# Sink attention: pieces and units in two phases, four score banks, and four of eight heads exponentiated by ScalarE straight from PSUM

## The diff under test

The interleaving is given up. `SLOT` becomes steps 12 to 23, so all 12 pieces come first (steps 0 to 11), then the 8 units in consecutive steps and their trailing steps. The banks are dealt out anew: pieces rotate over three banks, the transposed rotary pieces over two, the scores over two pairs, and the output of the second sequence has a bank of its own. A unit's scores wait for the unit two before.

Within a unit the negated peak is formed (minimum with the negated sinks). ScalarE exponentiates four heads, one 128-column instruction each, straight from their score bank, with the negated peak as bias and the row sum accumulated on the way. VectorE moves only the other four heads to SBUF; ScalarE exponentiates them there in one instruction, and VectorE sums only these. The factor 0.125, before an argument of the exponential, goes into two scaled tables of cosines and sines for q, made at the start of the sublayer. The preparation for the later sublayer moves from steps 14 to 18 to steps 6 to 10 on ScalarE, and from steps 16 to 19 to 13 to 16 on GpSimd.

```diff
--- before.py
+++ after.py
@@ -1957,7 +1957,7 @@
 
 
 
-    nc, HD = core.nc, 64
+    nc, HD, SCALE = core.nc, 64, 0.125
     w = core.weights("L2a")
     proj = {n: w[n].rearrange("p (k n) -> p k n", k=KD) for n in "qkv"}
     wo = w["o"].rearrange("p (m n) -> p m n", m=16)
@@ -1967,9 +1967,9 @@
     ROPES = [n for n in range(NP) if KINDS[n % NK] != "v"]
     NR = len(ROPES)
     LAG_X = 3
-    SLOT = [6, 7, 9, 10, 12, 13, 14, 15, 16, 17, 18, 19]
     LAG_T, LAG_O, LAG_Y = 2, 3, 4
-    STEPS = 20
+    SLOT = list(range(NP, NP + NU + LAG_Y))
+    STEPS = NP + NU + LAG_Y
     SM = 3
     block = core.sublayer()
     sem = lambda n: core.sem(f"L2a_{n}")
@@ -1979,21 +1979,21 @@
     raw, cos_part, sin_part, turned_in = (carve(2, 512) for _ in range(4))
     qT, kT, v = carve(2, 16, P), carve(2, 4, P), carve(2, 512)
     sm, pT, oT = carve(SM, 2, 512), carve(2, 512), carve(2, 512)
-    peak, sinks, sink_part, total = carve(2, 8), carve(32), carve(2, 8), carve(2, 8)
-    p_bank, x_bank, s_bank, t_bank, o_bank, y_bank = (
-        core.bank[0], core.bank[1], core.bank[2:4], core.bank[4:6], core.bank[6], core.bank[7])
-
-
-    piece_bank = lambda n: t_bank[1] if n % 2 == 1 and n < SLOT[LAG_T] else p_bank
-
-    sinks_done = sem("sinks_done")
+    peak_neg, sinks_neg, sink_part, total = carve(2, 8), carve(32), carve(2, 8), carve(2, 8)
+    tables = {"k": (core.constant("cos2"), core.constant("sin2")), "q": (s["xn"][:, B, 0:32], s["xn"][:, B, 32:64])}
+
+    s_banks, t_bank, o_bank, y_bank = (core.bank[0:2], core.bank[2:4]), core.bank[4:6], core.bank[6], (core.bank[7], core.bank[0])
+    piece_bank = lambda n: core.bank[2 + n % 3]
+    x_banks = core.bank[5:7]
+
+    tables_done = sem("tables_done")
     piece_made, piece_done, parts_done, roped = sem("piece_made"), sem("piece_done"), sem("parts_done"), sem("roped")
     rope_turned, rope_done = sem("rope_turned"), sem("rope_done")
     scores_made, peaks, peak_done, moved = sem("scores_made"), sem("peaks"), sem("peak_done"), sem("moved")
-    exp_done, summed, total_done, total_inv, p_done = (
-        sem("exp_done"), sem("summed"), sem("total_done"), sem("total_inv"), sem("p_done"))
-    p_turned, pT_done, o_made, oT_done, y_made, y_read, bias_added = (
-        sem("p_turned"), sem("pT_done"), sem("o_made"), sem("oT_done"), sem("y_made"), sem("y_read"), sem("bias_added"))
+    heads_done, exp_done, summed, total_done, total_inv, p_done = (
+        sem("heads_done"), sem("exp_done"), sem("summed"), sem("total_done"), sem("total_inv"), sem("p_done"))
+    p_turned, pT_done, o_made, oT_done, y_made, bias_added = (
+        sem("p_turned"), sem("pT_done"), sem("o_made"), sem("oT_done"), sem("y_made"), sem("bias_added"))
     n_vector, n_gpsimd, n_tensor, n_scalar = normalise(core, s)
     fours = lambda a: a.rearrange("p (m d) -> p m d", m=4)
 
@@ -2019,8 +2019,8 @@
                 p8 = sm[:, u % SM, :, :].rearrange("p e (m d) -> p (e m) d", m=4)
                 nc.gpsimd.tensor_tensor(p8, p8, total[:, u % 2, :].unsqueeze(2).to_broadcast([P, 8, P]),
                                         ALU.mult).then_inc(p_done, 1)
-            if step >= 16:
-                core.ahead["L2f"].rest(pool, step - 16)
+            if NP < step <= NP + 4:
+                core.ahead["L2f"].rest(pool, step - NP - 1)
 
     @block.tensor
     def _(pe):
@@ -2031,10 +2031,8 @@
             if step < NP:
                 n, i, kind = step, step // NK, KINDS[step % NK]
                 rhs = proj["q"][:, :, 512 * int(kind[1]):512 * int(kind[1]) + 512] if kind[0] == "q" else proj[kind]
-                if n >= SLOT[LAG_T]:
-                    pe.wait_ge(piece_done, n)
-                elif n >= 2:
-                    pe.wait_ge(piece_done, n - 1)
+                if n >= 3:
+                    pe.wait_ge(piece_done, n - 2)
                 for k in range(KD):
                     last = nc.tensor.matmul(piece_bank(n)[:, :], xcur[:, k, i * P:(i + 1) * P], rhs[:, k, :],
                                             start=(k == 0), stop=(k == KD - 1))
@@ -2042,21 +2040,24 @@
             if step - LAG_X in ROPES:
                 r = ROPES.index(step - LAG_X)
                 pe.wait_ge(roped, r + 1)
-                if r:
-                    pe.wait_ge(rope_done, r)
+                if r >= 2:
+                    pe.wait_ge(rope_done, r - 1)
                 for h in range(4):
-                    last = nc.tensor.transpose(x_bank[:, h * P:(h + 1) * P],
+                    last = nc.tensor.transpose(x_banks[r % 2][:, h * P:(h + 1) * P],
                                                turned_in[:, r % 2, h * P:(h + 1) * P], core.ident)
                 last.then_inc(rope_turned, 1)
             if step in SLOT[:NU]:
                 u = SLOT.index(step)
                 i, a = u // 4, u % 4
                 pe.wait_ge(rope_done, ROPES.index(NK * i + 2 + a) + 1)
-                if u:
-                    pe.wait_ge(moved, u)
+                if u == 1:
+                    pe.wait_ge(piece_done, NP - 1)
+                if u >= 2:
+                    pe.wait_ge(moved, u - 1)
+                    pe.wait_ge(heads_done, u - 1)
                 for m in range(4):
                     for e in range(2):
-                        last = nc.tensor.matmul(s_bank[e][:, m * P:(m + 1) * P],
+                        last = nc.tensor.matmul(s_banks[u % 2][e][:, m * P:(m + 1) * P],
                                                 qT[e * HD:(e + 1) * HD, i, 4 * a + m, :],
                                                 kT[e * HD:(e + 1) * HD, i, a, :], start=True, stop=True)
                 last.then_inc(scores_made, 1)
@@ -2065,6 +2066,9 @@
                 pe.wait_ge(p_done, u + 1)
                 if u:
                     pe.wait_ge(pT_done, u)
+                else:
+                    pe.wait_ge(piece_done, NP)
+                    pe.wait_ge(rope_done, NR - 1)
                 for e in range(2):
                     for m in range(4):
                         last = nc.tensor.transpose(t_bank[e][:, m * P:(m + 1) * P],
@@ -2076,6 +2080,8 @@
                 pe.wait_ge(pT_done, u + 1)
                 if u:
                     pe.wait_ge(oT_done, u)
+                else:
+                    pe.wait_ge(rope_done, NR)
                 for e in range(2):
                     kv = 2 * a + e
                     last = nc.tensor.matmul(o_bank[e * HD:(e + 1) * HD, :], v[:, i, kv * HD:(kv + 1) * HD],
@@ -2086,9 +2092,10 @@
                 i, a = u // 4, u % 4
                 pe.wait_ge(oT_done, u + 1)
                 if a == 0 and i:
-                    pe.wait_ge(y_read, i)
+                    pe.wait_ge(moved, NU - 1)
+                    pe.wait_ge(heads_done, NU - 1)
                 for m in range(4):
-                    last = nc.tensor.matmul(y_bank[:, 0:D], oT[:, u % 2, m * P:(m + 1) * P], wo[:, 4 * a + m, :],
+                    last = nc.tensor.matmul(y_bank[i][:, 0:D], oT[:, u % 2, m * P:(m + 1) * P], wo[:, 4 * a + m, :],
                                             start=(a == 0 and m == 0), stop=(a == 3 and m == 3))
                 if a == 3:
                     last.then_inc(y_made, 1)
@@ -2110,39 +2117,53 @@
                 r, i, kind = ROPES.index(n), n // NK, KINDS[n % NK]
                 act.wait_ge(rope_turned, r + 1)
                 out = qT[:, i, 4 * int(kind[1]):4 * int(kind[1]) + 4, :] if kind[0] == "q" else kT[:, i, :, :]
-                nc.scalar.copy(out, fours(x_bank[:, :])).then_inc(rope_done, 1)
+                nc.scalar.copy(out, fours(x_banks[r % 2][:, :])).then_inc(rope_done, 1)
             if step in SLOT[:NU]:
                 u = SLOT.index(step)
+                act.wait_ge(peak_done, u + 1)
+                if u >= SM:
+                    act.wait_ge(p_turned, u - SM + 1)
+                if u >= 2:
+                    act.wait_ge(total_inv, u - 1)
+                for m in range(4):
+                    last = nc.scalar.activation(sm[:, u % SM, 0, m * P:(m + 1) * P], s_banks[u % 2][0][:, m * P:(m + 1) * P],
+                                                ACT.Exp, bias=peak_neg[:, u % 2, m:m + 1],
+                                                accum_out=total[:, u % 2, m:m + 1])
+                last.then_inc(heads_done, 1)
                 act.wait_ge(moved, u + 1)
-                nc.scalar.activation(sink_part[:, u % 2, :], sink_part[:, u % 2, :], ACT.Exp, scale=0.125)
-                nc.scalar.activation(sm[:, u % SM, :, :], sm[:, u % SM, :, :], ACT.Exp, scale=0.125).then_inc(exp_done, 1)
+                nc.scalar.activation(sink_part[:, u % 2, :], sink_part[:, u % 2, :], ACT.Exp)
+                nc.scalar.activation(sm[:, u % SM, 1, :], sm[:, u % SM, 1, :], ACT.Exp).then_inc(exp_done, 1)
             if step in SLOT[LAG_O:LAG_O + NU]:
                 u = SLOT.index(step) - LAG_O
                 act.wait_ge(o_made, u + 1)
                 nc.scalar.copy(oT[:, u % 2, :], o_bank[:, :]).then_inc(oT_done, 1)
-            if 14 <= step < 18:
```

(40 more changed lines are left out.)

## The program it belongs to

```python
q = jnp.einsum('bqm,muh->bquh', hidden_states, Wq) + bq
k = jnp.einsum('bkm,mvh->bkvh', hidden_states, Wk) + bk
v = jnp.einsum('bkm,mvh->bkvh', hidden_states, Wv) + bv
q = _interleaved_rope(q, cos, sin) * SCALE  # SCALE = 64 ** -0.25
k = _interleaved_rope(k, cos, sin) * SCALE
...
scores = jnp.einsum('bquh,bkuh->buqk', q, k)
combined = jnp.concatenate([scores, sink_logits], axis=-1)
probs = jax.nn.softmax(combined.astype(jnp.float32), axis=-1)
attn = probs[..., :-1]
out = jnp.einsum('buqk,bkuh->bquh', attn, v)
return jnp.einsum('bquh,uhm->bqm', out, Wo) + bo
...
x = x + _L2_attn_ref(_layernorm(x, axis=-1), ...)
```

## Where the time went without the edit

| | |
|---|---|
| median time | 626.15 us |
| profiled execution: its time, and the span of the slowest core (core 1) | 624.8 us, 623.0 us |
| spans of the 8 cores | 606.6 to 623.0 us |
| mean granted TensorE clock of core 1 | 0.928 |
| busy over the whole span | PE 87%, DVE 61%, ACT 53%, POOL 42% |
| this sublayer: first piece on VectorE, last addition to x | 413.39 us, 498.49 us |
| 463 to 485 us (units only, 22.0 us) | PE busy 18.28 us, DVE 17.89, ACT 10.52, POOL 7.44; granted clock 1.00 |
| 485 to 498.5 us (tail, 13.5 us) | PE busy 11.69 us, DVE 1.97, ACT 7.31 |

### One profiled run, no edit

How to read it: one execution, slowest core, us unless ns; L and a number is a source line. 1 busy time by engine, 2 the same in 40 slices (tenths; PEclk the granted TensorE clock), 3 DMA queues, 4 the chain that set the end, 5 groups by cost and what they waited for, 6 DMA issues and landing times. The chain is left out here.

```text
span 623.0 us, 10520 instructions; the slowest of 8 cores (606.6 to 623.0 us)
## 1 busy us (share of the span) xinstructions
PE 543.8 (87%) x3692; PEld 451.3 (72%) x3692; DVE 378.7 (61%) x1027; ACT 328.2 (53%) x729; POOL 262.2 (42%) x238
## 2 busy tenths in 40 slices
PE   3999987898799789999989998987788867779997
PEld 3999974554599679995558987844456557659997
DVE  2577766899445546677855424259988243366554
ACT  4877733998466375542556853302235412256663
POOL 1556533011448254412988741224343410144884
PEclk8999997799779999999999999998889976699999
DMA  8980008400380460005000009230000069200000
GB/s 240 321 288 5 2 1 272 152 1 2 102 314 2 155 259 2 3 1 208 31 1 1 2 1 335 113 115 1 1 0 1 1 239 383 107 0 2 3 1 18
DMA packets 4068, 57.33 MB, mean 92 GB/s; under 512 B 560, under 2 KB 816, under 8 KB 1840
## 3 DMA queue, kind: packets, MB, share of 16 engines
q1 hardware_dynamic: 4016, 56.66, 25.8%
HBM read 56.40 MB, written 0.26 MB: 91 GB/s over the span
## 5 line engine op out<-in xcount | busy, mean ns | idle before, releaser
L1062 POOL TENSOR_TENSOR exact_parts<-arena,exact_parts 128x768 fp32r<-128x768 f32 (+1 forms) x43 | 76.2, 1777 | 48.5 <-PE bank L1152 20.9
L1111 PE MATMUL bank<-exact_parts 128*128 128x256 f32 x164 | 45.8, 299 | 0.0
L1112 PE MATMUL bank<-exact_parts 128*128 128x256 f32 x164 | 45.3, 296 | 0.0
L224 POOL TENSOR_TENSOR arena<-arena 128x1 f32<-128x1 f32 x24 | 12.8, 551 | 74.2 <-DVE arena L204 72.9
L1053 ACT ACTIVATE exact_parts<-arena 128x768 fp32r<-128x768 f32 (+1 forms) x43 | 34.9, 822 | 4.6 <-PEq L2887 4.6
L180 PE MATMUL bank<-const_sb 128*128 128x128 f32 x160 | 27.3, 340 | 11.0 <-DMA const_sb<-in_const 4.0
L180 PEld LDWEIGHTS bank<-const_sb 128*128 128x128 f32 x160 | 25.1, 247 | 14.5 <-DMA const_sb<-in_const 4.0
L1117 PE MATMUL bank<-exact_parts 128*128 128x256 f32 x164 | 34.5, 296 | 0.0
L1111 PEld LDWEIGHTS bank<-exact_parts 128*128 128x128 f32 x164 | 33.8, 206 | 0.0
L1112 PEld LDWEIGHTS bank<-exact_parts 128*128 128x128 f32 x164 | 33.7, 205 | 0.0
L1188 ACT ACTIVATE exact_parts<-bank 128x256 fp32r<-128x256 f32 x43 | 16.5, 384 | 32.3 <-DVE bank L1232 29.2
(11 more groups left out here) (376 smaller groups left out, 1820.3 us busy)
## 6 DMA issues: line engine op xcount, KB each, us to landing
arena<-in_w_L3f SPq DMA_DIRECT2D x1, 9616.0 KB, 33.0
arena<-in_w_L0a SPq DMA_DIRECT2D x7, 1280.0 KB, 23.5
arena<-in_w_L2a SPq DMA_DIRECT2D x1, 6800.0 KB, 23.2
arena<-in_w_L1a SPq DMA_DIRECT2D x1, 6280.0 KB, 23.5
arena<-in_w_L1x SPq DMA_DIRECT2D x1, 6272.0 KB, 21.1
arena<-in_w_L0f SPq DMA_DIRECT2D x1, 6088.0 KB, 23.6
arena<-in_w_L1f SPq DMA_DIRECT2D x1, 3608.0 KB, 11.7
arena<-in_w_L3sel SPq DMA_DIRECT2D x1, 1408.0 KB, 35.9
```

Of the source, the lines that this page charges most:

```text
L1062: nc.gpsimd.tensor_tensor(exact(wl[:, i % LOW_SLOTS, :]), chunk_w[:, order[i], :], wh[:, i % SLOTS, :], ALU.subtract).then_inc(wl_done, 1)
L1111: nc.tensor.matmul(banks[n], high[:, n * KD + k, :], xh[:, k, :], start=(k == 0), stop=False)
L1112: nc.tensor.matmul(banks[n], high[:, n * KD + k, :], xl[:, k, :], start=False, stop=False)
```

## Timing with the edit

The kernel now needs 1.1% less time.

The changed kernel takes 622.52 us (median of 16 runs) against 625.49 us for the kernel before (15 runs timed with it). In some executions the cores of one die get a lower clock and take some per cent longer, and every ratio here leaves those out. The ratio is 0.9885, 95% interval 0.9844 to 0.9925: faster by 1.15%, or 7.2 us (4.7 to 9.8), and within 2%. The profiled execution took 614.59 us.

A forecast was written before the change was run, and what follows sets the result against it. VectorE was taken as the bound: a period of 6.28 - 0.3 - 0.6 = about 5.35 us brings the last peaks 3.9 us earlier, the tail gives 0.8 us, together about 4.7 us: 621.5 us, 8 times in 10 between 615.5 and 627.

The forecast's parts named there:

- VectorE is the bound: Units-only stretch: VectorE sets the 6.28 us period; TensorE, with 5.2 us of work per unit, lies just below.
- its wait for the exponential grows but stays: VectorE in each unit: the 1.22 us wait for ScalarE's exponential remains after the change and gets longer.
- The four small exponentials take 1.6 us: ScalarE after the peak: four small exponentials at 0.4 us each with bias and sum, 1.6 us together.
- the whole answer, from the minimum to the sum, 2.3 us: ScalarE's exponentials, sinks and other half with hand-over: 2.3 us, against 2.6 us before.
- the 0.6 us that would have eaten the gain: ScalarE: if small exponentials cost 0.6 us each, the period is back at 6.2 us and the gain is gone.
- what follows it, the sum above all: VectorE per unit: half of the 1.22 us sum goes, 0.6 us less of summing.
- the period was predicted as 5.35 us: VectorE's unit loop: 6.28 - 0.3 - 0.6 = about 5.35 us per unit.
- Pieces cost VectorE the same, and the last five take about 11 us: VectorE before the units: piece cost unchanged, the other five take about 11 us more, so units start at 440.0.
- the forecast 3.9: Up to the last unit's peaks: reached at 477.5 against 481.34, a gain of 3.9 us.
- The tail loses 0.8 us: After the last unit's peaks: its own chain is 0.8 us shorter, the rest of the tail unchanged.
- The way to a longer time: Dense unit phase: TensorE loses its clock as in the interleaved stretch, costing about 7 us unhidden, 628 us in total.
- the forecast 0.15 us a unit: Unit phase after the change: TensorE lies only 0.15 us per unit under the bound.

## Looking back

### Why the prediction was right

**The outcome.** The prediction was 621.5 us, a gain of 4.7 us over 626.15, in a range of 615.5 to 627. Measured were 622.52 us, and a gain by ratio of 7.2 us (4.7 to 9.8). Inside the sublayer the gain was 91.7 - 86.8 = 4.9 us on the mean of the cores. The other 2.3 us of the ratio are not explained by anything in the sublayer; the rest of the kernel was 0.9 us shorter on the mean of the cores in the two profiles, and 4.9 us lies within the interval. That 622.52 us lies 1 us from the forecast is in part luck: it is the median of all 16 executions, 614.56 to 632.65 us, while those behind the ratio have a median of 616.3 us.

**The main cause.** A unit that runs alone costs VectorE 5.38 us instead of 6.28. From the minimum with the sinks to the sum it takes 2.18 us instead of 2.62, because one 0.6 us move is gone and ScalarE starts on four heads without waiting for a move; from the sum to the next peaks it takes 1.12 us instead of 1.58. Half of the sum is gone, but accumulating it on ScalarE costs time there: with all eight heads summed by VectorE the period was 5.50 us, so the shorter sum is worth only 0.12 us a unit. In two phases this pays only because the scores have two pairs of banks: with one pair such a unit took 5.92 us at full clock and 7.0 to 8.1 us around a stretch of low clock, and the sublayer 95.3 us. Put together, the sublayer took:

| | old unit body | new unit body |
|---|---|---|
| old order, one pair of score banks | 91.7 us | 88.8 us |
| two phases, two pairs | 94.7 us | 86.8 us |
| two phases, one pair | not run | 95.3 us |

Read down, the two phases cost 3.0 us with the old body and gain 2.0 us with the new one. Read across, the new body gains 2.9 us in the old order and 7.9 us in the new one. The parts don't add up: the two phases paid only together with the new body and both pairs. Two pairs in the old order were not run, so what the order gives apart from the banks is open.

**Step by step.**

- *VectorE is the bound, and its wait for the exponential grows but stays.* Right: the wait went from 1.22 to 1.39 us.
- *The four small exponentials take 1.6 us, and the whole answer, from the minimum to the sum, 2.3 us.* Slightly too much: they took 1.38 us with the reads of their sums (0.345 us each, far from the 0.6 us that would have eaten the gain), and the whole answer 2.18 us. The answer therefore got 0.44 us shorter, where 0.3 was forecast, and what follows it, the sum above all, 0.46, where 0.6 was. The two misses cancel: the period was predicted as 5.35 us and was 5.38 us.
- *Pieces cost VectorE the same, and the last five take about 11 us.* A little too much. On VectorE all twelve took 438.15 - 412.18 = 26.0 us, where the prediction had 26.6. The first unit of the new phase was also cheaper (4.77 us), since no scaling by GpSimd was running yet and its minimum took 0.17 us instead of 0.80. So against core 1 of the kernel before, from which the prediction started, core 6 gained 4.9 us up to the last peaks and not 3.9. But that core 1 had itself lost about 1.1 us in one interleaved unit, at a lower granted clock than cores 0, 2 and 3. On the mean of all cores the front part gained 4.1 us. That the forecast 3.9 comes so near is therefore luck in part.
- *The tail loses 0.8 us.* Right: 17.1 to 16.4 us, and 17.6 to 16.8 on the mean of the cores.
- *Nothing was said of what the order itself costs.* The sum counted the time to the last peaks as a whole and so held it, but the prediction read as if the new body alone were the gain. With the two phases and the old body the kernel ran 4 us slower than before: VectorE waited for ScalarE in all seven units up to the last peaks (7.7 us) instead of in four (4.3 us), since no pieces filled the wait, and the tail was 1.2 us longer.
- *The way to a longer time: TensorE loses its clock and costs 7 us, "while nothing hides it".* The premise came true and the consequence did not. TensorE was granted 0.82 to 0.86 of its clock over the unit phase on every core, which is 10 to 14 us at 1.2 GHz. On five of eight cores this cost nothing: the period stayed 5.38 us. On the other three the sublayer took about 1.1 us more. There is more room than the forecast 0.15 us a unit, since TensorE needs 5.05 us for a unit and not 5.2. What else hides the backlog was not taken apart; with one pair of score banks it was not hidden. This is core 2, where a second drop came when TensorE had full units of work (windows per unit):

```profile
454.60:460.60 6.00, 6.00 (x31) 3.53 (x29) 4.22 (x10) 3.58 (x13) 2.94 (x2) 0.69 0.00 0
460.60:466.70 6.10, 6.10 (x46) 4.19 (x45) 4.31 (x11) 3.58 (x13) 2.95 (x2) 1.00 0.01 3
466.70:472.10 5.40, 5.28 (x40) 3.49 (x36) 3.80 (x9) 3.67 (x13) 1.90 (x1) 1.00 0.00 0
```

TensorE's backlog reached the loop through ScalarE, whose copies of an earlier unit's transposed probabilities (L2113) stand ahead of the new exponentials. There ScalarE waited 2.51 us for the value matmuls (L2087), made the copies and began the exponentials (L2129) at 463.44 us, 0.72 us after the minimum (L2209) had been made:

```profile
461.92 0.80 DVE L2209 TENSOR_TENSOR arena<-arena 128x8 f32<-128x8 f32 x1
...
462.48 1.08 ACT L2113 COPY arena<-bank 128x512 f32<-128x512 f32 x2 [2.51 <-PE bank L2087]
463.44 0.39 ACT L2129 ACTIVATE arena<-bank,arena 128x128 f32<-128x128 f32 x1
```

With one pair of score banks a longer drop (granted 0.73 to 0.77 over the units) did what the prediction had feared: units took 7.0 to 8.1 us instead of 5.9.

**Two readings beside the Trainium skill.** The minimum with the sinks takes 0.17 us in the first unit and 0.80 us in later ones, and there it ends when GpSimd's scaling ends (471.92 and 471.90 us on core 6). The Trainium skill, page "SBUF — State Buffer", section "SBUF: two separate sides", says that VectorE and GpSimd share a pair of ports under an exclusive lock, which a VectorE instruction with two SBUF inputs also needs while GpSimd reads SBUF; this trace agrees. The Trainium skill, page "Perfetto Trace Analysis", section "Optimizing Scalar/DVE Operations", says that offloading some work to ScalarE may make sense where VectorE is saturated. The runs here agree, with a condition: in two phases with a second pair of banks the new body gained 7.9 us. In the old order with one pair it gained 2.9 us, none of it in the stretch of units alone, where the period was 6.41 us, no better than the 6.28 us before.

### What to carry to other kernels

When a second engine reads its input straight from a PSUM bank, the bank is held until that engine comes to it, and the engine joins the loop that makes the next contents; try a second set of banks for the loop in the same change. An interleaved order may be what hides a wait: before separating phases, see which instructions stand between the wait's two ends. A bound engine that waits for an answer to its own work can often be given the next item's first step, which here, in one profiled execution, took another 3.2 us off the sublayer.

### What the runs showed of the hardware

- An exponential with an accumulated sum is two instructions on ScalarE (366 and 203 ns for 128 columns). They overlap, so that four pairs took 1.38 us; without the sums VectorE's wait for ScalarE was 0.36 us shorter.
- TensorE fell from 2.4 to 1.2 GHz in the middle of a busy sublayer, in the kernel before too (granted 0.80 over 34 us). On core 6 of the changed kernel it fell 1.2 us into a wait of 2.56 us, in the tail of the kernel with the old body at the end of one of 2.08 us. A single wait of that length is not what each drop needs: on core 2 of the changed kernel it fell at 437.8 us, while TensorE worked on scores after waits of 0.82, 0.81 and 1.03 us and before one of 2.33 us began (PE 0.71 of 1.20 us busy, granted 1.00; then busy throughout, granted 0.50):

```profile
436.60:437.80 1.20, 0.71 (x12) 0.75 (x14) 0.21 (x1) 1.20 (x5) 0.00 (x0) 1.00 0.00 0
437.90:438.40 0.50, 0.50 (x7) 0.29 (x4) 0.40 (x2) 0.14 (x1) 0.00 (x0) 0.50 0.00 0
```

- What such a stretch of low clock cost differed with the slack between TensorE and the loop that bounds: nothing on five cores of the changed kernel, about 1.1 us on three, and 1.1 to 2.2 us in each of three units where one pair of banks had put TensorE in the loop.
